# Recomputing the scatter one-hots of two attention passes instead of storing and loading them

## The chip, the core and the metric

One program runs on one core of a Trainium2 chip. TensorE (PE) multiplies, VectorE (DVE) and ScalarE (ACT) do elementwise work, GpSimd (POOL) issues the indexed row gathers, SyncE (SP) issues the other DMAs. The metric is the device time of one execution in microseconds (us), the median of several runs; lower is better.

## The reference

Four graph-network layers run one after the other on 3125 nodes of 64 features and 53125 edges that are sorted by destination. Each adds its input and normalises:

```python
x = _layernorm(x + _L0_gnn_ref(...))   # two GAT convolutions: 8 heads of 32, then 1 head of 64
x = _layernorm(x + _L1_gnn_ref(...))   # edge-filtered convolution
x = _layernorm(x + _L2_gnn_ref(...))   # two transformer convolutions, 2 heads of 64
x = _layernorm(x + _L3_gnn_ref(...))   # two weighted sums over edges, mixed by attention
```

The change touches the second GAT convolution (GAT2 below) and the two transformer convolutions (T1 and T2). T1 and T2 compute, for each edge, the dot product of a query row of its destination and the key row of its source, the softmax of these over the edges of one destination, and the weighted sum of value rows into the destination:

```python
alpha = jnp.einsum('ehc,ehc->eh', qi, kj) / jnp.sqrt(...)
amax = jax.ops.segment_max(alpha, dst, num_segments=n)
ex = jnp.exp(alpha - amax[dst])
a = ex / (jax.ops.segment_sum(ex, dst, num_segments=n)[dst] + 1e-16)
out = jax.ops.segment_sum(a[:, :, None] * vj, dst, num_segments=n).mean(axis=1) + x @ ws + bs
```

## The kernel before

The nodes are held as 25 blocks of 128. The sorted edges are cut into 440 steps of 128 edges, so that a step touches one block of destinations; 8 steps are a group, and there are 55 groups (`REAL`). One function, `attend`, runs every attention pass. Its work by group g:

- **Gather.** POOL issues eight indirect DMAs (L569), one for each step, each of 128 source rows.
- **Scores.** TensorE multiplies the turned one-hots of a group (row = destination, column = edge) with the node table, so that each edge gets its destination's row (L655, 24 bf16 matmuls a group in T1 and T2). VectorE multiplies those rows with the gathered ones (L851, two instructions) and, after the sums that stand between, reduces them to scores (L860).
- **Softmax** of a chunk of groups, in parts called 0 to 4 (L863 to L952), once the chunk's scores are there. The chunks have 15, 14, 11, 7, 5 and 3 groups.
- **Sums** of a group. ScalarE scales the gathered rows by the weights (L781, 16 instructions a group in T1 and T2, L791 in GAT2). TensorE multiplies each step's scatter one-hot (row = edge, column = destination, fp32, 128 by 128) with the step's scaled rows (L726). VectorE adds each product to the sums of its block (L1005), eight additions a group. Three PSUM banks hold products, so TensorE is at most three steps ahead of the additions (L724). The block's place is read from a table into registers by a load of eight numbers after each group (L336, called from L1035).

The order in which groups pass these stages is written out by one generator, `order` (L512 to L552), which every engine follows. A step of that order is: scores of g, a part of the softmax, then the sums of one or two older groups, then the reduction of g. It spreads the groups whose weights are ready over the steps until the next chunk is ready. From the second chunk on, steps with two groups of sums come first and steps with one group follow; in T1 and T2 there are ten steps with two groups (17, 31 to 33, 42 to 45, 49, 50), 27 with one, and eight groups after the last scores, a stretch called the tail here. In the first 17 steps there are no sums.

The scatter one-hots are made by comparing an index row with each edge's destination place (`compare_steps`, L342 to L351, L347 is the comparison, eight a group). In GAT2 VectorE makes them during the sums of the group before, after the fourth addition (L1006, L1007), and SyncE stores each to HBM (L616), 512 KB. T1 and T2 do not compare: SyncE loads each group's one-hots from there into two buffers (L581), each load behind the sums that free its buffer (L619), and TensorE waits for the load (L706). The turned one-hots are stored and loaded in the same way (L605, L578), and that is the same in both kernels.

Of the kernel before, what the change touches and what calls it, by code (L numbers as in the profile page):

```python
# [15 lines left out]
P = 128  # L16
# [6 lines left out]
G = 8  # L23
# [4 lines left out]
REAL = -(-STEPS // G)  # L28
# [13 lines left out]
F32 = mybir.dt.float32  # L42
# [14 lines left out]
def build(nc, a, out):  # L57

    with ExitStack() as ctx:
# [366 lines left out]
        def attend(table, H, tab, hid, chunks, first=None, keep=False, beside=None, last=None):  # L426
# [4 lines left out]
            dot = hid is None  # L431
# [5 lines left out]
            two = H < 8  # L437
# [16 lines left out]
            oh = view(arena, 0 if dot else at + SLOTS * G * P // 2, 2, G * P)  # L454
# [39 lines left out]
            gathered = [sem_take("gathered") for _ in range(8)]  # L494
            oh_in = [sem_take("onehots_in") for _ in range(2)]
            ohT_in = [sem_take("onehotsT_in") for _ in range(SLOTS)]
            oh_made, ohT_made, measured = sem_take("onehots_made"), sem_take("onehotsT_made"), sem_take("distances_made")
            oh_kept = [sem_take("onehots_kept") for _ in range(2)]
            ohT_kept = [sem_take("onehotsT_kept") for _ in range(SLOTS)]
# [57 lines left out]
            with nc.Block() as block:  # L557
# [17 lines left out]
                def _(sp):  # L575
# [3 lines left out]

                    def load_one(g):  # L580
                        sp.dma_start(oh[:, g % 2, :], onehot_dram[g]).then_inc(oh_in[g % 2], 16)  # L581

                    def load_flags(c):
# [11 lines left out]
                    load_flags(0)  # L595
                    if dot:
                        sp.wait_ge(parted, 1)
                        for g in range(2):
                            load_one(g)
                    for what, n in order():  # L600
                        if what == "scores":
# [5 lines left out]
                            if was >= 0 and was + SLOTS < REAL:  # L607
# [4 lines left out]
                                load_T(was + SLOTS)  # L612
                        if what == "sums" and keep:
                            s = n[0]
                            sp.wait_ge(oh_made, s + 1)
                            sp.dma_start(onehot_dram[s], oh[:, s % 2, :]).then_inc(oh_kept[s % 2], 16)  # L616
                        if what == "sums" and dot and n[0] + 2 < REAL:

                            sp.wait_ge(done, (n[0] + 1) * G)  # L619
                            load_one(n[0] + 2)  # L620
                        if what == "softmax" and n[1] == 3 and n[0] + 1 < len(chunks):
# [7 lines left out]
                    if keep:  # L629
                        for k in range(SLOTS):  # L630
                            sp.wait_ge(ohT_kept[k], 16 * len(range(k, REAL, SLOTS)))
                        for k in range(2):
                            sp.wait_ge(oh_kept[k], 16 * len(range(k, REAL, 2)))

                @block.tensor
                def _(pe):
# [66 lines left out]
                    def sums(s):  # L703

                        if dot:
                            pe.wait_ge(oh_in[s % 2], 16 * (s // 2 + 1))  # L706
                        else:
                            pe.wait_ge(oh_made, s + 1)
                        if s in starts and s:
# [120 lines left out]
                def _(dve):  # L830
# [123 lines left out]
                    def onehots(s):  # L954
                        if s >= 2:

                            dve.wait_ge(done, (s - 1) * G)
                            if keep:
                                dve.wait_ge(oh_kept[s % 2], 16 * (s // 2))
                        compare_steps(oh[:, s % 2, :].rearrange("p (j e) -> p j e", j=G), s * G).then_inc(oh_made, 1)  # L960

                    def messages_of(s):
                        if two and not dot:
                            onehots(s)
# [625 lines left out]

        onehot_dram = nc.dram_tensor("onehots", (REAL, P, G * P), F32).ap()
        onehotT_dram = nc.dram_tensor("onehots_turned", (REAL, P, G * P), BF16).ap()
# [575 lines left out]
```

## Time and profile before

The three timed runs gave 4076.15, 4082.19 and 4082.24 us.

| what | value |
|---|---|
| median of the runs | 4082.19 us |
| the profiled execution's own time | 4084.07 us |
| its span | 4082.2 us |
| PE matmul busy | 2375.3 us, 58% |
| DVE busy | 1992.6 us, 49% |
| ACT busy | 1778.7 us, 44% |
| POOL busy | 2542.6 us, 62% |
| DMA moved | 334.63 MB |
| one-hot loads in T1 and T2 | 110 of 512.0 KB |
| one-hot stores in GAT2 | 55 of 512.0 KB |

Busy time is the time in which an engine worked; register and semaphore instructions do not count. All shares are means over stages of different kinds: GAT2 runs from about 830 to 1436 us of the span, T1 from about 2150 to 2757, T2 from about 2779 to 3375. What a change in them is worth is read from the steps of those stages, with what each engine waited for, and not from the shares.

### The profile page before, as it was taken

Reading aid. Unit: us, or ns where it says so; the run is one execution under the profiler, and the core shown is the slowest. Engines: PE = TensorE matmul, PEld = TensorE weight load, DVE = VectorE, ACT = ScalarE, POOL = GpSimd, SP = SyncE. Lnnn points to the kernel's source line nnn. Section 1 sums busy time; section 2 is a strip of 40 time slices with the busy share of each in tenths; the row PEclk is TensorE's granted clock in tenths of the full one; section 3 lists DMA queues with packets and bytes.
Section 4 is the critical chain, followed back from the end, with each engine's and each line's share of the span. In section 5 each row is a group of like instructions: output and inputs, shape, how many; then the busy total and the mean of one; then the engine's idle time right before and its main releaser. Section 6 shows DMA issues by size and latency. Waiting matters only on the chain. (4 is left out here: it accounts for less than half of the span.)

```text
span 4082.2 us, 49393 instructions
## 1 busy us (share of the span) xinstructions
PE 2375.3 (58%) x11270; PEld 1842.5 (45%) x11270; DVE 1992.6 (49%) x6217; ACT 1778.7 (44%) x4575; POOL 2542.6 (62%) x2653
## 2 busy tenths in 40 slices
PE   4377777211566649888854467775477774333344
PEld 2244444101455627666643355564355553333332
DVE  3488888501355636555525345565345564111115
ACT  1355554122354429988820045560045562334431
POOL 0777773067777427777716777745777754777760
PEclk8677778655555555555555578875568785665656
DMA  2454552132554312222202233432234331111110
GB/s 80 135 145 137 143 139 73 35 98 74 144 147 139 122 42 56 52 52 52 50 9 64 61 110 122 127 110 59 58 108 130 122 114 31 27 27 27 27 23 8
DMA packets 251731, 334.63 MB, mean 82 GB/s; under 512 B 90295, under 2 KB 145465, under 8 KB 251464
## 3 DMA queue, kind: packets, MB, share of 16 engines
q1 hardware_dynamic: 159944, 199.58, 15.2%
q0 software_dynamic: 91520, 131.96, 13.8%
q8 instruction: 111, 1.82, 0.2%
q14 instruction: 156, 1.28, 0.1%
HBM read 278.21 MB, written 53.08 MB: 81 GB/s over the span
## 5 line engine op out<-in xcount | busy, mean ns | idle before, releaser
L569 POOL DMA_INDIRECT x_all<-table,src_i x1760 | 1693.1, 962 | 938.8 <-issue 531.1
L309 POOL DMA_INDIRECT x_all<-table,src_i x880 | 844.5, 960 | 464.1 <-issue 267.5
L726 PE MATMUL ps<-x_all,arena 128*128 128x272 f32 (+1 forms) x1760 | 569.1, 484 | 207.8 <-DVE arena L1005 114.4
L726 PEld LDWEIGHTS ps<-x_all,arena 128*128 128x128 f32 x1760 | 401.6, 290 | 346.4 <-DVE x_all L969 163.3
L781 ACT ACTIVATE work<-x_all,score 128x65 f32<-128x65 f32 x1760 | 430.1, 335 | 236.8 <-PE ps L726 194.6
L347 DVE TENSOR_SCALAR arena<-lane,dsel 128x128 f32<-128x128 f32 x1320 | 281.1, 300 | 450.6 <-PE ps L372 447.5
L726 PE MATMUL ps<-work,arena 128*128 128x130 f32 x1760 | 351.9, 354 | 203.3 <-DVE x_all L1005 171.9
L655 PE MATMUL ps<-arena 128*128 x2640 | 366.6, 267 | 169.7 <-DVE x_all L851 113.0
L726 PEld LDWEIGHTS ps<-work,arena 128*128 128x128 f32 x1760 | 295.8, 242 | 243.5 <-DVE x_all L1005 205.5
L372 PE MATMUL ps<-arena 128*128 128x128 f32 x880 | 203.8, 425 | 346.6 <-ACT arena L409 346.6
L655 PEld LDWEIGHTS ps<-arena 128*128 128x128 bf16 x2640 | 268.8, 102 | 273.7 <-issue 196.4
L409 ACT ACTIVATE arena<-x_all,score 128x64 f32<-128x64 f32 x880 | 216.0, 333 | 346.3 <-DMA x_all<-table,src_i 346.3
L372 PEld LDWEIGHTS ps<-arena 128*128 128x128 f32 x880 | 189.5, 327 | 362.2 <-issue 362.2
L1005 DVE TENSOR_TENSOR arena<-arena,ps 128x272 f32 (+1 forms) x880 | 282.4, 327 | 109.2 <-PE ps L726 82.6
L851 DVE TENSOR_TENSOR x_all<-ps,x_all 128x520 f32<-128x520 f32 x220 | 143.7, 695 | 359.1 <-DMA x_all<-table,src_i 263.8
L1005 DVE TENSOR_TENSOR x_all<-x_all,ps 128x130 f32 x880 | 238.6, 289 | 102.0 <-PE ps L726 69.1
L372 PE MATMUL ps<-x_all,arena 128*128 128x65 f32 x880 | 201.9, 421 | 98.4 <-DVE x_all L1815 97.0
L798 ACT COPY work<-ps 128x256 f32<-128x256 f32 (+13 forms) x32 | 11.2, 350 | 532.1 <-PE ps L668 532.1
L372 PEld LDWEIGHTS ps<-x_all,arena 128*128 128x128 f32 x880 | 191.8, 330 | 108.4 <-issue 108.4
L751 ACT ACTIVATE arena<-arena,minus_lane 128x1024 bf16<-128x1024 bf16 x110 | 125.1, 1137 | 216.9 <-DMA arena<-dst_in_block 216.9
L651 PE MATMUL ps<-arena 128*128 x880 | 111.7, 183 | 170.0 <-DVE x_all L845 124.0
L844 DVE TENSOR_REDUCE work<-ps 128x64 f32<-128x192 f32 (+1 forms) x110 | 29.5, 268 | 349.3 <-DMA x_all<-table,src_i 308.0
(300 smaller groups left out, 3318.8 us busy)
## 6 DMA issues: line engine op xcount, KB each, us to landing
arena<-onehots SPq DMA_DIRECT2D x110, 512.0 KB
x_all<-table,src_i POOLq DMA_INDIRECT x2640
arena<-dst_in_block SPq DMA_DIRECT2D x110, 256.0 KB, 3.6
onehots<-arena SPq DMA_DIRECT2D x55, 512.0 KB, 2.7
arena<-onehots_turned SPq DMA_DIRECT2D x110, 256.0 KB
onehots_turned<-arena SPq DMA_DIRECT2D x55, 256.0 KB, 3.3
arena<-ea_in SPq DMA_DIRECT2D x440, 32.0 KB
score<-flags SPq DMA_DIRECT2D x104, 32.0 KB
```

The source lines that it names most:

```text
L309: pool.indirect_dma_start(out=xa[:, n, 0:D], out_offset=None, in_=table, in_offset=bass.IndirectOffsetOnAxis(ap=src_i[:, n:n + 1], axis=0) ...
L347: last = V.tensor_scalar(onehots_of[:, j, :], lane[:, :], dsel[:, n0 + j:n0 + j + 1], None, ALU.is_equal)
L372: return nc.tensor.matmul(at[:, bass.ds(place, row.shape[1])], onehot, row, start=False, stop=False)
L409: last = nc.scalar.activation(messages[:, g % 2 * G + j, h * D:(h + 1) * D], xa[:, g * G + j, 0:D], ACT.Copy, scale=weight[:, g * G + j, h ...
L569: pool.indirect_dma_start(out=xr[:, n % (held * G), 0:width], out_offset=None, in_=table, in_offset=bass.IndirectOffsetOnAxis(ap=src_i[:, ...
L651: last = nc.tensor.matmul(ps[:, g % 2, j * 3 * H:(j + 1) * 3 * H], ohT[:, g % SLOTS, j * P:(j + 1) * P], node_rows, start=True, stop=True)
L655: last = nc.tensor.matmul(ps[:, j // 2, (j % 2) * 256:(j % 2) * 256 + F], ohT[:, g % SLOTS, j * P:(j + 1) * P], node_rows[:, k * F:(k + 1) ...
L726: nc.tensor.matmul(ps[:, STEP_BANK + n % BANKS, 0:W], oh[:, s % 2, j * P:(j + 1) * P], row, start=True, stop=True).then_inc(done, 1)
L751: nc.scalar.activation(ohT[:, g % SLOTS, :], ohT[:, g % SLOTS, :], ACT.Abs, bias=minus_lane[:, :]).then_inc(measured, 1)
L781: last = nc.scalar.activation(messages[:, s % 2, j, h * X1:(h + 1) * X1], xr[:, n % (held * G), :], ACT.Copy, scale=sc[:, n, h:h + 1])
L851: last = V.tensor_tensor(prod.rearrange("p (b j) (h x) -> p b j h x", j=2, h=H)[:, :, j], ps[:, 0:4, j * 256:j * 256 + F].rearrange("p b ( ...
L1005: V.tensor_tensor(at, at, ps[:, STEP_BANK + n % BANKS, 0:W], ALU.add).then_inc(summed, 1)
```

## The change

The scatter one-hots of T1 and T2 are no longer read from HBM. VectorE compares them anew, at the place in the additions where GAT2 does it. GAT2 no longer stores them. All that waited for those loads and stores goes too.

```diff
-                    def load_one(g):
-                        sp.dma_start(oh[:, g % 2, :], onehot_dram[g]).then_inc(oh_in[g % 2], 16)
...
-                    if dot:
-                        sp.wait_ge(parted, 1)
-                        for g in range(2):
-                            load_one(g)
...
-                        if what == "sums" and keep:
-                            s = n[0]
-                            sp.wait_ge(oh_made, s + 1)
-                            sp.dma_start(onehot_dram[s], oh[:, s % 2, :]).then_inc(oh_kept[s % 2], 16)
-                        if what == "sums" and dot and n[0] + 2 < REAL:
-
-                            sp.wait_ge(done, (n[0] + 1) * G)
-                            load_one(n[0] + 2)
...
                     def sums(s):
 
-                        if dot:
-                            pe.wait_ge(oh_in[s % 2], 16 * (s // 2 + 1))
-                        else:
-                            pe.wait_ge(oh_made, s + 1)
+                        pe.wait_ge(oh_made, s + 1)
...
                             dve.wait_ge(done, (s - 1) * G)
-                            if keep:
-                                dve.wait_ge(oh_kept[s % 2], 16 * (s // 2))
                         compare_steps(oh[:, s % 2, :].rearrange("p (j e) -> p j e", j=G), s * G).then_inc(oh_made, 1)
 
                     def messages_of(s):
-                        if two and not dot:
+                        if two:
                             onehots(s)
...
-        onehot_dram = nc.dram_tensor("onehots", (REAL, P, G * P), F32).ap()
```

The order on VectorE in T1, in the additions of one group and what follows. Additions are `TENSOR_TENSOR x_all<-x_all,ps`, `ISA` rows set the block's address. Before, from the fourth addition on:

```order
L1005 TENSOR_TENSOR x_all<-x_all,ps 128x130
L1005 ISA
L1005 TENSOR_TENSOR x_all<-x_all,ps 128x130
L1005 ISA
L1005 TENSOR_TENSOR x_all<-x_all,ps 128x130
L1005 ISA
L1005 TENSOR_TENSOR x_all<-x_all,ps 128x130
L1005 ISA
L1005 TENSOR_TENSOR x_all<-x_all,ps 128x130
L336 TENSOR_LOAD step_i
L860 TENSOR_REDUCE score<-x_all 128x16
```

And the same place of the changed kernel, where the addition is L981 and the reduction L838:

```order
L981 TENSOR_TENSOR x_all<-x_all,ps 128x130
L347 TENSOR_SCALAR arena<-lane,dsel 128x128 x8
L981 ISA
L981 TENSOR_TENSOR x_all<-x_all,ps 128x130
L981 ISA
L981 TENSOR_TENSOR x_all<-x_all,ps 128x130
L981 ISA
L981 TENSOR_TENSOR x_all<-x_all,ps 128x130
L981 ISA
L981 TENSOR_TENSOR x_all<-x_all,ps 128x130
L336 TENSOR_LOAD step_i
```

Eight comparisons stand between the fourth and the fifth addition, and the register load of the next group follows four additions after them. At the first group of a chunk eight more stand ahead of all additions, here at the second chunk of T1 (L829 is the product of the scores, L962 to L968 rescale the open block):

```order
L829 TENSOR_TENSOR x_all<-ps,x_all 128x4x130 x2
L347 TENSOR_SCALAR arena<-lane,dsel 128x128 x8
L962 TENSOR_SCALAR small<-ps 128x1
L963 TENSOR_TENSOR small<-ps,small 128x2
L968 ISA
L968 TENSOR_TENSOR x_all<-x_all,small 128x2x130
```

Over each of T1 and T2 VectorE gets 55 groups of eight comparisons. On the other four engines TensorE's, ScalarE's and GpSimd's orders stay as they are, and SyncE's loses the DMAs of the one-hots, so that in T1 the loads of the turned ones follow each other.

## Rows read from the trace of the kernel before

**Rows 1.** Busy time by stage: T1, T2 (columns: PE, PEld, DVE, ACT, POOL, clock, DMA, GB/s).

```profile
2150.00:2757.00 607.00, 385.93 (x2333) 307.31 (x2333) 323.51 (x776) 224.59 (x906) 421.53 (x440) 0.70 0.33 100
2785.00:3375.00 590.00, 381.64 (x2313) 304.51 (x2313) 322.13 (x770) 221.69 (x901) 417.55 (x436) 0.70 0.33 99
```

**Rows 2.** Timeline of POOL in T1 (start, duration, engine, line, what, idle before).

```profile
2691.54 0.94 POOL L569 DMA_INDIRECT x_all<-table,src_i  x1 [0.30 <-issue]
```

**Rows 3.** Waits of PE in T1, 2340 to 2757 (total us, times, longest).

```profile
PE ps L726 <- DMA arena<-onehots: 0.3, 1, 0.3
```

**Rows 4.** Waits of DVE in T1, 2350 to 2490: steps 17 to 30.

```profile
DVE x_all L851 <- DMA x_all<-table,src_i: 42.7, 11, 4.8
```

**Rows 5.** Waits of DVE in T1, 2490 to 2530: steps 31 to 34.

```profile
DVE x_all L851 <- DMA x_all<-table,src_i: 2.3, 1, 2.3
```

**Rows 6.** Waits of DVE in T1, 2530 to 2600: steps 35 to 41.

```profile
DVE x_all L851 <- DMA x_all<-table,src_i: 22.3, 6, 4.5
```

**Rows 7.** Waits of DVE in T1, 2600 to 2724: steps 42 to 53.

```profile
DVE x_all L851 <- DMA x_all<-table,src_i: 8.1, 4, 2.4
```

**Rows 8.** Timeline of DVE in T1: two groups, then a step with one.

```profile
2504.33 0.80 DVE L1005 TENSOR_TENSOR x_all<-x_all,ps 128x130 f32 x3
2505.32 0.81 DVE L1005 TENSOR_TENSOR x_all<-x_all,ps 128x130 f32 x3 [0.19 <-PE ps L726]
...
2507.39 0.81 DVE L1005 TENSOR_TENSOR x_all<-x_all,ps 128x130 f32 x3 [0.57 <-PE ps L726]
...
2523.25 1.31 DVE L851 TENSOR_TENSOR x_all<-ps,x_all 128x520 f32<-128x520 f32 x2 [1.72 <-PE ps L655]
...
2530.37 1.31 DVE L851 TENSOR_TENSOR x_all<-ps,x_all 128x520 f32<-128x520 f32 x2 [1.64 <-PE ps L655]
```

**Rows 9.** Timeline of DVE in T1: one group in a step that waits for gathers.

```profile
2409.19 0.79 DVE L1005 TENSOR_TENSOR x_all<-x_all,ps 128x130 f32 x3
2410.48 2.03 DVE L1005 TENSOR_TENSOR x_all<-x_all,ps 128x130 f32 x5 [0.50 <-PE ps L726]
```

**Rows 10.** Timeline of DVE in GAT2: a group of sums with its comparisons.

```profile
1279.84 0.22 DVE L1005 TENSOR_TENSOR arena<-arena,ps 128x66 f32 x1 [0.22 <-PE ps L726]
1279.98 1.66 DVE L347 TENSOR_SCALAR arena<-lane,dsel 128x128 f32<-128x128 f32 x8
1281.56 0.65 DVE L1005 TENSOR_TENSOR arena<-arena,ps 128x66 f32 x3
1282.68 0.22 DVE L1005 TENSOR_TENSOR arena<-arena,ps 128x66 f32 x1 [0.48 <-PE ps L726]
1284.69 0.67 DVE L1005 TENSOR_TENSOR arena<-arena,ps 128x66 f32 x3 [1.79 <-PE ps L726]
```

**Rows 11.** Register loads of DVE, L336, GAT2, 1000 to 1380 (ns min/median/max).

```profile
L336 DVEq TENSOR_LOAD <-step_i x46: 594/1657/2059, 1018.9 to 1374.3; - x46
```

**Rows 12.** The same in GAT2 after its last gather, 1380 to 1430.

```profile
L336 DVEq TENSOR_LOAD <-step_i x8: 718/1184/1191, 1381.7 to 1429.2; - x8
```

**Rows 13.** The same in T1, 2340 to 2760.

```profile
L336 DVEq TENSOR_LOAD <-step_i x54: 593/596/601, 2352.4 to 2751.8; - x54
```

**Rows 14.** Busy time in two stretches with two groups a step: T1, then GAT2.

```profile
2503.00:2523.00 20.00, 16.93 (x113) 12.95 (x112) 13.35 (x38) 14.94 (x63) 15.13 (x17) 1.00 0.48 159
1278.00:1302.00 24.00, 17.74 (x81) 15.72 (x80) 13.43 (x68) 10.42 (x29) 18.22 (x20) 0.50 0.52 159
```

**Rows 15.** Timeline of DVE in GAT2: its first addition, behind the first comparisons.

```profile
1014.63 0.22 DVE L1005 TENSOR_TENSOR arena<-arena,ps 128x66 f32 x1 [0.90 <-PE ps L726]
```

**Rows 16.** Timeline of DVE in T1: the tail's first, a late and its last additions.

```profile
2724.48 0.80 DVE L1005 TENSOR_TENSOR x_all<-x_all,ps 128x130 f32 x3
...
2749.59 0.80 DVE L1005 TENSOR_TENSOR x_all<-x_all,ps 128x130 f32 x3 [1.20 <-PE ps L726]
...
2755.99 0.29 DVE L1005 TENSOR_TENSOR x_all<-x_all,ps 128x130 f32 x1 [0.29 <-DVE x_all L1005]
```

**Rows 17.** Timeline of POOL in GAT2, a gather issued while DVE compares.

```profile
1085.52 1.07 POOL L569 DMA_INDIRECT x_all<-table,src_i  x1 [0.30 <-issue]
```

More of the change, by code:

```diff
@@ L494, in attend @@
             gathered = [sem_take("gathered") for _ in range(8)]
-            oh_in = [sem_take("onehots_in") for _ in range(2)]
             ohT_in = [sem_take("onehotsT_in") for _ in range(SLOTS)]
             oh_made, ohT_made, measured = sem_take("onehots_made"), sem_take("onehotsT_made"), sem_take("distances_made")
-            oh_kept = [sem_take("onehots_kept") for _ in range(2)]
             ohT_kept = [sem_take("onehotsT_kept") for _ in range(SLOTS)]
@@ L631, in _ @@
                             sp.wait_ge(ohT_kept[k], 16 * len(range(k, REAL, SLOTS)))
-                        for k in range(2):
-                            sp.wait_ge(oh_kept[k], 16 * len(range(k, REAL, 2)))
                 @block.tensor
```

## The prediction, made before the changed kernel was run

> **What bounds the kernel now.** I read the stages first, then the waits of VectorE stretch by stretch in T1, then its timeline in single steps, because the change adds work to VectorE alone. The two stages are alike in every column, 607 and 590 us, with VectorE busy a little over half [rows 1], so what T1 shows is taken twice. That share misleads: two regimes alternate. POOL issues a gather every 0.94 + 0.30 = 1.24 us [rows 2], a few more hundredths on the mean, so a group of eight lands every 10.0 us. In a step with one group of sums VectorE waits at its next product L851 for those rows: 42.7 us in 11 waits in steps 17 to 30 [rows 4], 22.3 us in 6 in steps 35 to 41 [rows 6]. In steps with two groups there are few such waits: 2.3 us in steps 31 to 34 [rows 5], 8.1 us in steps 42 to 53 [rows 7]. There a step is a loop of additions paced by TensorE's products and then TensorE's scores for the next step. A one-group step which has its data takes 2530.37 - 2523.25 = 7.12 us; 1.64 to 1.72 us of it is VectorE waiting for the scores [rows 8]. The reader is to see that a gather wait is not all free: about 1.6 us of each is also needed by the scores.
>
> **What is taken away.** TensorE waited 0.3 us in all of T1 for one-hots from HBM [rows 3], so the loads gone are worth nothing in T1 and T2. In GAT2 the store and its wait go. The step there with two groups is held by VectorE's own sequence [rows 10], which keeps its comparisons; less DMA traffic may shorten its register loads, from 0 to 7 us over the pass. I take 2 us, near the lower end, since gathers set the pace of most steps.
>
> **What is added, one group.** Eight comparisons stand after the fourth addition. In GAT2 the fifth addition starts 1281.56 - 1279.84 = 1.72 us after the fourth [rows 10]; additions in T1 are 0.07 us longer, so 1.79. TensorE has meanwhile run three products ahead, so the eighth addition follows the fifth by one turn of three: 0.99 us where TensorE is fast [rows 8], 1.29 where slow [rows 9]. First to eighth addition is then 0.99 + 1.79 + 0.99 = 3.77 us fast and 1.29 + 1.79 + 1.29 = 4.37 slow. Today it is 0.99 + 0.99 + 0.22 = 2.20 fast [rows 8] and 3.03 slow [rows 9]. A group costs 1.57 more if fast stays fast, 1.34 if slow stays slow, 2.17 if fast becomes slow. The granted clock was 1.00 (2.4 GHz) in the two-group steps of T1 and 0.50 (1.2 GHz) in those of GAT2, where VectorE's comparisons held TensorE back and it was busy 17.74 of 24 us [rows 14]. After the change T1's look like GAT2's, so a part may go slow. I take 1.35 us in the gather-paced stretches and 1.6 elsewhere, near the row of fast additions.
>
> **What is added, the register load.** The load L336 stands after each group. In T1, with no comparison ahead, its 54 took 593 to 601 ns [rows 13]. In GAT2, with comparisons ahead, the median of 46 is 1657 ns [rows 11], and 1184 after the last gather [rows 12]. At the group boundary that is a start 1284.69 - 1282.68 = 2.01 us after the last addition [rows 10], against 2507.39 - (2504.33 + 2.20) = 0.86 in T1 [rows 8]. So it costs 0 to 1.15 us, and I take 0.9 while gathers run and 0.6 in the tail. At the end of a step it lies beside the 1.6 us that the scores need; between two groups and in the tail it is in the open. The Trainium skill, "DMA: Bandwidth & Descriptors", section "Latency and other measured facts", gives a floor of about 600 ns for a `tensor_load`; T1's rows agree with it, GAT2's lie far above. By the page as the whole cost this part of the sum would be nothing, which is a rival below.
>
> **What is added, the start of a chunk.** Its first group is now compared ahead of all its additions, and TensorE waits for it: 1.65 us of comparisons, 0.90 us until the first product is there [rows 15]. I take 2.5, for four chunk starts in the steps and one in the tail.
>
> **The sum for T1.** Delay grows by what a step adds and shrinks by its free wait (gather wait less 1.6 us each), never below nothing.
> - Steps 17 to 30: 15 groups x 1.35, one boundary 0.9, one start 2.5, together 23.7 us; free 42.7 - 11 x 1.6 = 25.1 [rows 4]. Hidden, about 1 us carried on, as the free time does not lie evenly.
> - Steps 31 to 34: 7 x 1.6 + 3 x 0.9 + 2.5 = 16.4; free 2.3 - 1.6 = 0.7 [rows 5]. +15.7.
> - Steps 35 to 41: 7 x 1.35 = 9.5; free 22.3 - 6 x 1.6 = 12.7 [rows 6]. -3.2.
> - Steps 42 to 53: 18 x 1.6 + 6 x 0.9 + 2 x 2.5 = 39.2; free 8.1 - 4 x 1.6 = 1.7 [rows 7]. +37.5.
> - Tail: eight groups between 2724.48 and 2755.99, with nothing to wait for but TensorE and ScalarE [rows 16]. Seven have comparisons: 7 x (1.6 + 0.6) + 2.5 = 17.9, less about 2 for waits such as the 1.20 us that the longer sequence swallows. +15.9.
>
> Together 1 + 15.7 - 3.2 + 37.5 + 15.9 = 66.9 us. Gathers run on beside it, as 40 groups are held and the delay never reaches that far, so nothing else grows. T2 the same. 2 x 66.9 - 2 = +132 us on the profiled execution's 4084.1 gives 4216; its time lay 1.9 us above the median of the runs, so the median to expect is about **4214 us**.
>
> **Bounds.** Low: 1.34 a group, load at 0, chunk start 1.7 (comparisons alone). The stretches give, in their order, 0 carried, 7 x 1.34 + 1.7 - 0.7 = 10.4, then -3.3, then 18 x 1.34 + 3.4 - 1.7 = 25.8, and in the tail 7 x 1.34 + 1.7 - 2 = 9.1: 42 us a stage, 84 in all, 7 off for GAT2: 4159. High: 2.17 a group outside the gather-paced stretches, load 1.15, start 3: 7 x 2.17 + 3.5 + 3 - 0.7 = 21.0, -3.2, 18 x 2.17 + 6.9 + 6 - 1.7 = 50.3, tail 7 x (2.17 + 1.15) + 3 - 2 = 24.2, 1 carried: 93 a stage, 4268.
>
> **Rivals.**
> - *The load stays at 0.6 us* in T1 and T2, because what lengthens it in GAT2 is something else than comparisons. For: only GAT2 shows it. Against: those of GAT2's loads that had no comparison ahead are the row's minimum, 594 ns [rows 11]. The sum loses 0.9 x 9 + 0.6 x 7 = 12.3 a stage: 4214 - 25 = 4189.
> - *TensorE drops to 1.2 GHz* in the two-group steps and the tail, as in GAT2 [rows 14]: 32 groups x (2.17 - 1.6) = 18 a stage: 4214 + 36 = 4250.
> - *Comparisons starve the gathers.* The Trainium skill, "SBUF — State Buffer", section "Who interferes with whom", says that a `tensor_scalar` in a two-port mode takes the port pair that VectorE shares with GpSimd for its whole length. As a mechanism here: 1.65 us of blocked issue for each of 55 groups would add up to 91 us to the gathers of a stage, and with the tail 107, for 4294. Against: a gather issued beside GAT2's comparisons took 1.07 us for 0.94 [rows 17, 2], which is 0.13 a group and 7 us a stage, most of it behind the delay.
> - *All of it is hidden and less traffic helps*, the other side. VectorE's gather waits in T1, 42.7 + 2.3 + 22.3 + 8.1 = 75.4 us [rows 4 to 7], nearly equal 55 x 1.35 = 74, so if waits anywhere could pay for work anywhere, GAT2's 7 us would remain: 4075. It decides only if the gathers of a two-group step were late anyway; its rows say 2.3 us. Were half the delay so covered, the result is still slower.
>
> **How the numbers follow.** Forecast 0.55, short load 0.15, low clock 0.22, starved gathers 0.03, all hidden 0.03, and 0.02 for a change that is not what it says (a comparison dearer than GAT2's). A difference under 0.2% (8 us) can't be told from none here. Faster over 0.2%: 0.02; within: 0.02; slower: 0.96. The range reaches from 4165 to 4258: from a little above the low bound to a little below the high one, past the short load and the low clock.
>
> **What would show it.** In the changed profile: L347 with 2200 comparisons at about 300 ns; the gap between fourth and fifth addition near 1.8 us; loads L336 in T1 at 1.2 us or more; gather waits of T1 after step 30 nearly gone; the stages longer by 60 to 70 us each with the last gather of each at the same distance from its first; clock below 1.00 in two-group steps. The prediction is wrong if the gather waits are still there after step 42, if a two-group step takes under 13 us (10.0 plus 2 x 1.34), or if the gathers' pace changes.

## The result, and the profile after

The changed kernel took 4166.26 us in the median (4156.28 to 4170.22, four runs) where the kernel before took 4079.81 us (4076.15 to 4082.24, four runs on the same chip): a ratio of 1.0204, 95% interval 1.0186 to 1.0223, so 2% slower. The prediction had 4214 us, a range of 4165 to 4258 and 0.96 on slower. The sign was right and the time lies at the lower edge of the range; 132 us were expected and 86 came. A third of the price was not there, and that is what the experiments below look for. The profiled execution of the changed kernel took 4166.46 us.

The page of the changed kernel: span, busy time, granted clock in 40 slices, the packets of all DMAs, and the comparisons (line, engine, operation, count, busy us, mean ns, idle before).

```profile
span 4164.6 us, 50054 instructions
PE 2443.6 (59%) x11270; PEld 1893.5 (45%) x11270; DVE 2158.0 (52%) x7097; ACT 1780.0 (43%) x4575; POOL 2539.5 (61%) x2653
PEclk8677778555555555555555666665567665565566
DMA packets 227976, 248.15 MB, mean 60 GB/s; under 512 B 87655, under 2 KB 142825, under 8 KB 227704
L347 DVE TENSOR_SCALAR arena<-lane,dsel 128x128 f32<-128x128 f32 x2200 | 469.3, 299 | 449.8 <-PE ps L372 446.0
```

The change did what it says: 2200 comparisons of 299 ns, 86 MB less moved. VectorE's busy time grew from 1992.6 to 2158.0 us and POOL's did not grow. The next table has what shares can't show: the length of each stage, from the first gather of a stage to the first of the next, as the timelines of POOL give them (us). Where two more kernels of the experiments help to tell a real difference from one between executions, they stand beside it.

| stage | before | after | GAT2's half undone | no one-hots in T |
|---|---|---|---|---|
| GAT2 | 671.0 | 666.8 | 670.1 | 666.9 |
| between GAT2 and T1 | 660.9 | 657.8 | 656.3 | 655.7 |
| T1 | 617.0 | 664.5 | 659.7 | 617.7 |
| T2 | 632.4 | 677.9 | 676.9 | 632.8 |
| after T2 | 670.5 | 666.3 | 670.5 | 666.6 |

T1 grew by 47.5 us and T2 by 45.5, in place of 66.9 each. GAT2 gained 4.2 where 2 were forecast, and all kernels without a store there show 666 to 669 us. The stages that the change doesn't touch moved by 3 and 4 us from one execution to the next, also between kernels alike in them, so they are no effect. T1 and T2 themselves move too: three executions with the same code in them took 664.5, 659.7 and 663.7 us in T1 and 677.9, 676.9 and 677.3 in T2 (the changed kernel and the first two experiments below).

Where VectorE waited in T1, the answers to [rows 4 to 7] (line 829 is line 851 of before, 636 is 655, total us, times, longest): steps 17 to 30, then 31 to 34, 35 to 41, and from 42 to the first groups of the tail.

```profile
DVE x_all L829 <- DMA x_all<-table,src_i: 16.0, 6, 3.9
DVE x_all L829 <- PE ps L636: 11.3, 7, 1.9
...
DVE x_all L829 <- PE ps L636: 6.0, 4, 1.8
...
DVE x_all L829 <- PE ps L636: 9.8, 6, 1.9
...
DVE x_all L829 <- PE ps L636: 14.4, 11, 1.6
```

After step 30 no wait for a gather is left; 22.3 us of them stood in steps 35 to 41 before [rows 6]. The timeline of VectorE in T1 answers to [rows 8] (line 981 is line 1005 of before, the additions):

```profile
2502.42 0.79 DVE L981 TENSOR_TENSOR x_all<-x_all,ps 128x130 f32 x3
2503.71 0.29 DVE L981 TENSOR_TENSOR x_all<-x_all,ps 128x130 f32 x1 [0.50 <-PE ps L704]
2503.92 1.67 DVE L347 TENSOR_SCALAR arena<-lane,dsel 128x128 f32<-128x128 f32 x8
2505.51 0.79 DVE L981 TENSOR_TENSOR x_all<-x_all,ps 128x130 f32 x3
2506.80 0.29 DVE L981 TENSOR_TENSOR x_all<-x_all,ps 128x130 f32 x1 [0.50 <-PE ps L704]
2507.65 0.81 DVE L981 TENSOR_TENSOR x_all<-x_all,ps 128x130 f32 x3 [0.56 <-PE ps L704]
```

The fourth addition starts at 2503.71 and the fifth at 2505.51, 1.80 us later; 1.79 had been worked out. Behind the comparisons VectorE waits 0.50 us for TensorE again. First to eighth addition take 2506.80 - 2502.42 = 4.38 us, what the prediction had for a group at the low clock (4.37); another group, from 2516.54 to 2520.42, takes 3.88, near its 3.77 for the high one. At the boundary between two groups it waits 0.56, as before [rows 8], and not the 1.79 us of GAT2 [rows 10].

The register loads of VectorE (ns min/median/max), in GAT2 over the stretch of [rows 11], and in T1, to [rows 13]:

```profile
L336 DVEq TENSOR_LOAD <-step_i x47: 593/597/977, 1019.8 to 1379.0; - x47
L336 DVEq TENSOR_LOAD <-step_i x54: 593/596/606, 2351.2 to 2793.4; - x54
```

This is the surprise. In T1 the loads now stand behind comparisons and are as short as ever. In GAT2, where the comparisons are as they were and only the store is gone, the median fell from 1657 [rows 11] to 597 ns.

The granted clock (third number from the end; before it PE, PEld, DVE, ACT, POOL busy) of the changed kernel in two stretches of T1 with two groups in a step, in GAT2's, and in T1's tail:

```profile
2501.00:2529.00 28.00, 22.54 (x115) 18.16 (x114) 19.60 (x70) 16.13 (x67) 21.06 (x23) 0.68 0.17 46
2618.00:2659.00 41.00, 31.21 (x170) 24.80 (x169) 29.33 (x105) 23.63 (x97) 31.10 (x33) 0.71 0.18 47
1278.00:1302.00 24.00, 19.96 (x91) 17.70 (x91) 14.21 (x72) 11.57 (x30) 18.21 (x20) 0.50 0.31 73
2747.00:2790.00 43.00, 28.07 (x120) 23.75 (x120) 32.57 (x134) 29.30 (x121) 0.00 (x0) 0.60 0.00 1
```

and of the kernel before in the same stretches of T1:

```profile
2501.00:2529.00 28.00, 23.61 (x159) 17.96 (x158) 18.28 (x50) 20.45 (x86) 21.30 (x23) 1.00 0.47 155
2618.00:2659.00 41.00, 33.86 (x230) 25.56 (x229) 27.51 (x76) 25.66 (x106) 30.94 (x34) 0.95 0.47 155
2725.00:2757.00 32.00, 22.54 (x132) 18.61 (x132) 22.22 (x84) 25.84 (x107) 0.00 (x0) 0.92 0.29 100
```

The clock now changes between 2.4 and 1.2 GHz in all three stretches of T1 (0.68, 0.71 and 0.60), where it had been at 2.4 for all or nearly all of the time (1.00, 0.95 and 0.92).

### The profile page after: what moved, and what is told of

Its sections match the earlier page's. It is cut to its first block and busy times, and to the rows that moved or that the text cites. A ratio compares the mean times of both kernels' runs of the same rounds, so it can differ in the third digit from the quotient of the medians.

```text
span 4164.6 us, 50054 instructions
## 1 busy us (share of the span) xinstructions
PE 2443.6 (59%) x11270; PEld 1893.5 (45%) x11270; DVE 2158.0 (52%) x7097; ACT 1780.0 (43%) x4575; POOL 2539.5 (61%) x2653
## 5 line engine op out<-in xcount | busy, mean ns | idle before, releaser
L347 DVE TENSOR_SCALAR arena<-lane,dsel 128x128 f32<-128x128 f32 x2200 | 469.3, 299 | 449.8 <-PE ps L372 446.0
L704 PE MATMUL ps<-x_all,arena 128*128 128x272 f32 (+1 forms) x1760 | 559.9, 479 | 208.6 <-DVE arena L981 108.6
L704 PE MATMUL ps<-work,arena 128*128 128x130 f32 x1760 | 422.2, 395 | 195.0 <-DVE x_all L981 180.7
L704 PEld LDWEIGHTS ps<-work,arena 128*128 128x128 f32 x1760 | 343.4, 275 | 256.5 <-DVE x_all L981 242.6
L981 DVE TENSOR_TENSOR arena<-arena,ps 128x272 f32 (+1 forms) x880 | 281.4, 326 | 99.9 <-PE ps L704 73.5
L981 DVE TENSOR_TENSOR x_all<-x_all,ps 128x130 f32 x880 | 235.7, 286 | 104.3 <-PE ps L704 91.6
L829 DVE TENSOR_TENSOR x_all<-ps,x_all 128x520 f32<-128x520 f32 x220 | 143.6, 694 | 278.4 <-DMA x_all<-table,src_i 145.1
```

The costliest lines, as they stand in the source:

```text
L347: last = V.tensor_scalar(onehots_of[:, j, :], lane[:, :], dsel[:, n0 + j:n0 + j + 1], None, ALU.is_equal)
L704: nc.tensor.matmul(ps[:, STEP_BANK + n % BANKS, 0:W], oh[:, s % 2, j * P:(j + 1) * P], row, start=True, stop=True).then_inc(done, 1)
L829: last = V.tensor_tensor(prod.rearrange("p (b j) (h x) -> p b j h x", j=2, h=H)[:, :, j], ps[:, 0:4, j * 256:j * 256 + F].rearrange("p b ( ...
L981: V.tensor_tensor(at, at, ps[:, STEP_BANK + n % BANKS, 0:W], ALU.add).then_inc(summed, 1)
```

## The experiments

Each kernel is the changed kernel with one edit, so "the changed kernel" is what it is held against; its stages T1 and T2 took 664.5 and 677.9 us, and those of the kernel before 617.0 and 632.4. Every run was timed beside the kernel before on its own chip. On the chips of the first eight that took 4080 us, on that of the next three 4092 and of the last 4083, so ratios are compared. To compare with a total that was expected, the ratio times 4080 is given.

### What makes the register load long

**GAT2's half undone.** Stores and the comparisons' wait for them are back in GAT2; T1 and T2 compare.

```diff
+                        if what == "sums" and keep:
+                            s = n[0]
+                            sp.wait_ge(oh_made, s + 1)
+                            sp.dma_start(onehot_dram[s], oh[:, s % 2, :]).then_inc(oh_kept[s % 2], 16)
...
+                            if keep:
+                                dve.wait_ge(oh_kept[s % 2], 16 * (s // 2))
```

> The changed kernel with GAT2's half undone: GAT2 stores its one-hots again and its comparisons wait for the stores, T1 and T2 still compare. Theory A (in GAT2 the register load behind the comparisons was long because the store was reading SBUF): GAT2's register loads have a median near 1.6 us again and the stage is about 4 us longer than in the changed kernel; T1 and T2 stay at 664 and 678 us with loads of 0.6 us, since nothing is stored there; total 4168 to 4174 us. Theory B (the length comes with something else of the kernel before, such as the order of its instructions or the chip's run): GAT2's loads are 0.6 us or T1's grow; total 4162 to 4168 us.

Measured: 4170.99 us, ratio 1.0224 (1.0207 to 1.0241). GAT2's loads, then T1's:

```profile
L336 DVEq TENSOR_LOAD <-step_i x46: 687/1733/1839, 1024.2 to 1379.5; - x46
L336 DVEq TENSOR_LOAD <-step_i x54: 593/596/604, 2357.0 to 2795.0; - x54
```

Long loads come back with the store, in the stage that has it and in no other, and GAT2 is 670.1 us again.

**The wait without the store.** A wait that is already met stands ahead of GAT2's comparisons.

```diff
+                            if keep:
+                                dve.wait_ge(gathered[s % 8], 16 * G * (s // 8 + 1))
```

> The changed kernel with one more wait ahead of GAT2's comparisons, on a semaphore that DMAs increment and that is already there (the gather of the same group), and no store. Theory A: GAT2's register loads stay at 0.6 us, total as the changed kernel, 4164 to 4168 us. Theory B (the extra wait is the cause): loads of 1.2 to 2.1 us in GAT2, the stage 4 us longer, total 4168 to 4172 us.

Measured: 4169.33 us, ratio 1.0220 (1.0202 to 1.0238); GAT2 666.8 us. Its loads:

```profile
L336 DVEq TENSOR_LOAD <-step_i x46: 593/597/923, 1022.0 to 1373.6; - x46
```

The total lies in theory B's range, but the loads are short and the stage is as short as in the changed kernel, and these are what the theories differ in. The wait is not the cause: theory B falls.

**The store without the wait, in T1 and T2 too.**

```diff
+            quiet = view(arena, 3250 if dot else 10400, 1024)
...
+                        if what == "sums" and two:
+                            s = n[0]
+                            sp.wait_ge(oh_made, s + 1)
+                            sp.dma_start(onehot_dram[s], quiet).then_inc(oh_kept[s % 2], 16)
```

> The changed kernel plus a store of 512 KB for every group in GAT2, T1 and T2, read from a part of SBUF that nobody writes in the stage (4 KB of each partition, as the one-hots), so VectorE waits for none of these stores; the output is not touched. Theory A (traffic of the store lengthens the register load): loads of 1.2 to 2.1 us wherever the store is in flight, in GAT2 and now also in T1 and T2, median over 1 us in GAT2; T1 and T2 grow by up to the 12.3 us each that the prediction had put there, total 4172 to 4195 us. Theory B (the extra wait ahead of the comparisons made the load long): loads stay near 0.6 us in all three stages, total 4164 to 4170 us. Theory C (it needs the store of the very tile that VectorE writes): also 0.6 us; the run with GAT2's half undone would then still show long ones.

Measured: 4204.07 us, ratio 1.0309 (1.0290 to 1.0329). GAT2's loads, then T1's:

```profile
L336 DVEq TENSOR_LOAD <-step_i x45: 735/1436/2109, 1025.5 to 1373.5; - x45
L336 DVEq TENSOR_LOAD <-step_i x54: 594/1152/1791, 2357.3 to 2812.2; - x54
```

and VectorE in T1 around a boundary between two groups (990 is the line of the additions here):

```profile
2512.90 0.79 DVE L990 TENSOR_TENSOR x_all<-x_all,ps 128x130 f32 x3
2513.88 0.29 DVE L990 TENSOR_TENSOR x_all<-x_all,ps 128x130 f32 x1 [0.19 <-PE ps L713]
2515.86 0.81 DVE L990 TENSOR_TENSOR x_all<-x_all,ps 128x130 f32 x3 [1.70 <-PE ps L713]
```

Theory A stands, and theory C falls with B: a store out of a part of SBUF that nobody writes lengthens VectorE's register load in all three stages. Whether the reading of SBUF or the writing of HBM does it was not told apart. The boundary waits 1.70 us in place of 0.56, 1.14 more, where GAT2's rows had promised 1.15. T1 took 676.2 us and T2 692.3, which is 11.7 and 14.4 more; the prediction had priced long loads at 12.3 a stage. Its price was about right. Its condition, comparisons ahead, was not.

### What the comparisons cost, and what the loads had been worth

**Neither loads nor comparisons.**

```diff
-                        if two:
+                        if two and (not dot or s < 2):
                             onehots(s)
...
-                        pe.wait_ge(oh_made, s + 1)
+                        pe.wait_ge(oh_made, min(s + 1, 2) if dot else s + 1)
```

> The changed kernel, where T1 and T2 neither load one-hots nor compare them, except for the first two groups, whose one-hots are used for all later ones, so that the sums there are not the reference's. Theory A (the cost is the comparisons alone, and the loads that went were worth nothing): T1 and T2 take the 617 and 632 us of the kernel before within 3 us, total 4070 to 4078 us. Rival (the loads that went gave something back that the comparisons hide, by leaving the gathers or TensorE's weight loads undisturbed): T1 and T2 5 us or more shorter than before, total under 4066 us.

Measured: 4073.87 us, ratio 0.9989 (0.9978 to 1.0000); T1 617.7 us, T2 632.8. Theory A: the 110 loads of 512 KB were worth nothing in T1 and T2, and the whole growth is the comparisons. Of the 6 us under before, 4 are GAT2's.

**Half of them.**

```diff
-                        compare_steps(oh[:, s % 2, :].rearrange("p (j e) -> p j e", j=G), s * G).then_inc(oh_made, 1)
+                        some_of = range(0, G, 2) if dot and s >= 2 else range(G)
+                        for j in some_of:
+                            last = V.tensor_scalar(oh[:, s % 2, j * P:(j + 1) * P], lane[:, :], dsel[:, s * G + j:s * G + j + 1], None, ALU.is_equal)
+                        last.then_inc(oh_made, 1)
```

> The changed kernel with four comparisons for each group of T1 and T2 in place of eight (the first two groups whole; later the odd tiles keep older one-hots, so the sums there are not the reference's). Theory A (each comparison stands on the path at its own time, once the gathers no longer pace): T1's and T2's growth over the kernel before is halved, 92.8 to about 46 us, total 4116 to 4124 us. Rival D (a fixed price for breaking the row of additions, with TensorE drained and its clock down): less than a third comes back, total 4136 us or more. Rival E (the first part of each group's comparisons is hidden in waits): more than 60% comes back, total under 4110 us.

Measured: 4105.78 us, ratio 1.0062 (1.0046 to 1.0079); T1 631.2 us, T2 648.2. The first four comparisons of a group cost 14.2 and 15.8 us a stage and the second four 33.3 and 29.7. So 68% of the growth of the two stages went with half of the work, and the total is rival E's. Its reason, that the first comparisons of each group are hidden in waits, does not hold everywhere. Growth of T1 over the kernel before, by the starts of the products (us); the last column is the next experiment:

| part of T1 | changed kernel | half of them | TensorE kept busy |
|---|---|---|---|
| a plain step with two groups, mean of six | +3.50 | +1.74 | +3.20 |
| steps 35 to 41 together | -6.2 | -6.0 | -6.0 |
| steps 47, 48, 52, 53 together | -0.9 | -2.5 | +0.2 |
| tail | +14.6 | +5.3 | +11.6 |

In the steps with two groups four comparisons cost 0.87 us a group and eight 1.75: half the work, half the price (T2: 1.81 a step for 3.59). What makes the whole more than proportional is that steps 35 to 41 give back 6 us whether four or eight comparisons delay them, that the steps with parts of the softmax gain, and that the tail grows by a third only (in T2 by half, 6.3 for 13.3). A fixed price for the interruption (rival D) would show the reverse.

**TensorE kept busy.** 14 matmuls whose results nobody reads stand where TensorE waits during the comparisons.

```diff
+                            if dot and j == G - 1 and s < REAL - 1:
+                                for _ in range(14):
+                                    nc.tensor.matmul(ps[:, 0, 384:510], parts[:, 0, 0:P], parts[:, 0, 0:126], start=True, stop=True)
```

> The changed kernel with 14 short bf16 matmuls of 126 columns on TensorE ahead of the last tile of each group of T1 and T2, where TensorE waits for the bank that VectorE empties only behind the comparisons; their results go to an unused place. Theory F (part of the growth is TensorE's clock, which fell from 1.00 and 0.95 to 0.68 and 0.71 in the stretches with two groups in a step): the granted clock there rises towards 1.0 and 8 to 25 us come back, total 4140 to 4158 us. Rival (the clock is no term, VectorE is the bound in those steps): clock up or not, the time stays within 5 us of 4166. Other side: the 14 matmuls delay TensorE by up to 0.8 us in each group, total up to 4200 us.

Measured: 4159.95 us, ratio 1.0199 (1.0182 to 1.0216); T1 659.1 us, T2 674.4. The stretches with two groups, and the tail:

```profile
2498.00:2526.00 28.00, 22.16 (x175) 17.34 (x175) 20.91 (x76) 15.77 (x64) 21.10 (x23) 1.00 0.25 55
2615.00:2656.00 41.00, 33.09 (x264) 25.62 (x263) 30.20 (x111) 23.67 (x96) 31.08 (x33) 1.00 0.22 49
2744.00:2787.00 43.00, 31.02 (x228) 26.50 (x228) 33.78 (x147) 30.06 (x123) 0.00 (x0) 0.88 0.00 1
```

The clock is back at 1.00, and the stages are 5.4 and 3.5 us shorter, 9 of 93 us at most: T1's 659.1 us is no shorter than the 659.7 of an execution with the same code in T1 and a low clock. The total came out above what theory F allowed, and its interval overlaps that of the changed kernel. Only in the tail do all three executions with a low clock lie apart from this one: it grew by 14.6, 15.0 and 15.3 us in T1 and by 11.6 here, and by 13.3, 14.2 and 14.8 in T2 and by 10.1 here. The matmuls take some time of their own, so the clock may be worth a little more; it is not the main part.

### Where the comparisons stand

**In pairs behind the first four additions.**

```diff
-                            if j == 3 and ahead is not None:
+                            if j == 3 and ahead is not None and not dot:
                                 messages_of(ahead)
+                            if dot and ahead is not None and j < 4:
+                                for i in (2 * j, 2 * j + 1):
+                                    last = V.tensor_scalar(oh[:, ahead % 2, i * P:(i + 1) * P], lane[:, :],
+                                                           dsel[:, ahead * G + i:ahead * G + i + 1], None, ALU.is_equal)
+                                if j == 3:
+                                    last.then_inc(oh_made, 1)
```

> The changed kernel with the eight comparisons of T1 and T2 taken apart: two behind each of the first four additions of a group in place of eight behind the fourth. Theory A (VectorE is busy without a gap there, so that where its work stands makes no difference): same as the changed kernel, 4160 to 4168 us. Rival (VectorE waits 0.2 to 0.5 us for TensorE between additions, and a pair of comparisons fits in, and TensorE's clock holds up as it is never drained): a third to a half of the 92.8 us comes back, total 4120 to 4140 us.

Measured: 4124.38 us, ratio 1.0110 (1.0093 to 1.0127); T1 641.6 us, T2 656.5. The same work in the same group of additions, and 42 us are back: theory A falls.

**Behind the reduction,** for the last group ahead of a step.

```diff
                         if what == "reduce" and dot:
                             reduce(n)
+                            while owed:
+                                onehots(owed.pop())
...
+                            late = dot and n[1] is not None and items[at_item + 1][0] == "reduce"
+                            if late:
+                                owed.append(n[1])
```

> The changed kernel with the comparisons of a step's last group ahead moved: in T1 and T2 they stand behind the reduction of the scores, where VectorE waits for TensorE's next scores, in place of behind the fourth addition; those between two groups of one step stay. Theory A (that wait of about 1.6 us is TensorE's own work and takes the comparisons in): about 1.3 us of each step from 31 on comes back, some 25 steps in a stage, 60 us in both, total 4100 to 4125 us. Rival (the wait shrinks as TensorE is late by the same amount, since its product and sums wait for these one-hots): total 4150 to 4168 us.

Measured: 4132.61 us, ratio 1.0121 (1.0105 to 1.0138); T1 645.5 us, T2 660.9. VectorE at the end of a step (838 is the reduction, 829 the next product):

```profile
2511.86 1.24 DVE L838 TENSOR_REDUCE score<-x_all 128x16 f32<-128x1040 f32 x1 [0.37 <-issue]
2513.01 1.65 DVE L347 TENSOR_SCALAR arena<-lane,dsel 128x128 f32<-128x128 f32 x8
2514.57 1.30 DVE L829 TENSOR_TENSOR x_all<-ps,x_all 128x520 f32<-128x520 f32 x2
```

No wait is left ahead of the product, where 1.6 us stood: the eight comparisons fit in whole, as theory A has it. Yet 34 us came back and not 60. The 60 counted all steps from 31 on, while those between 35 and 41 are paced by gathers and 47, 48, 52 and 53 had not grown, so these had nothing to give. A plain step with two groups gave back 1.26 us (3.50 to 2.24).

**Both.** 

> Both placements together in T1 and T2: a step's last group ahead is compared behind the reduction, the others two by two behind the first four additions of a group. Spread alone gave 42 us back, behind the reduction alone 34 us. Theory S (the two fill different waits of VectorE, those for the sums and those for the scores, so the gains add): 4166 - 76, total 4085 to 4096 us. Rival (once VectorE's wait for the scores is filled, a two-group step is bound by VectorE itself and what spreading gives is less): total 4097 to 4115 us.

Measured: 4115.6 us, ratio 1.0062 (1.0046 to 1.0077), or 4105 on 4080; T1 636.7 us, T2 649.8. The rival: of 76 us, some 60 came. The gains don't add.

**One behind each addition, and TensorE waits tile by tile.**

```diff
+                    def compare_tile(s, j):
+                        V.tensor_scalar(oh[:, s % 2, j * P:(j + 1) * P], lane[:, :],
+                                        dsel[:, s * G + j:s * G + j + 1], None, ALU.is_equal).then_inc(oh_made, 1)
...
+                            if dot and ahead is not None and not put_off:
+                                compare_tile(ahead, j)
...
-                        pe.wait_ge(oh_made, s + 1)
+                        pe.wait_ge(oh_made, s * G + 1 if dot else s + 1)
...
+                            if dot and j:
+                                pe.wait_ge(oh_made, n + 1)
```

> One comparison behind each of the eight additions of a group in T1 and T2, and TensorE waits for the one-hot of its own tile in place of the whole group's. Theory S (the longest waits for TensorE's sums stand at the end of a group and between two groups, 0.2 to 0.6 us each, and only there does a comparison cost nothing): 8 to 20 us under the run with pairs (4124), total 4104 to 4117 us. Rival (the waits only move, as TensorE is the slower of the two by as much): total 4120 to 4130 us.

Measured: 4094.36 us beside 4091.74, ratio 1.0005 (0.9995 to 1.0015), or 4082 on 4080: better than either theory. T1 622.9 us, T2 639.0. VectorE in a two-group step (991 is the addition, 935 the comparison), and TensorE's clock around it:

```profile
2506.14 0.28 DVE L991 TENSOR_TENSOR x_all<-x_all,ps 128x130 f32 x1
2506.34 0.40 DVE L935 TENSOR_SCALAR arena<-lane,dsel 128x128 f32<-128x128 f32 x1
2506.54 0.28 DVE L991 TENSOR_TENSOR x_all<-x_all,ps 128x130 f32 x1
2506.74 0.28 DVE L935 TENSOR_SCALAR arena<-lane,dsel 128x128 f32<-128x128 f32 x1
...
2515.61 1.30 DVE L831 TENSOR_TENSOR x_all<-ps,x_all 128x520 f32<-128x520 f32 x2 [1.80 <-PE ps L636]
```

```profile
2503.00:2531.00 28.00, 23.95 (x145) 17.48 (x144) 22.72 (x89) 18.53 (x77) 21.07 (x22) 1.00 0.22 56
```

A tile takes 2506.54 - 2506.14 = 0.40 us with its comparison. Without it TensorE gave three tiles in 0.99 us [rows 8], 0.33 each. So of the 0.20 us of a comparison only 0.07 shows, about 0.5 us in a group of eight, where the same eight in one row cost 1.75. TensorE is no longer held by three full banks for up to 1.4 us, and TensorE's clock is at 1.00 in this stretch. The run changes two things, where the comparisons stand and how finely TensorE waits for them; which gave how much was not told apart. Steps 32, 33, 43 to 45 take 10.8 to 11.1 us; before 10.0 to 10.4, in the changed kernel 13.2 to 14.1.

**Tile by tile, and behind the reduction.** 

> One comparison behind each addition where another group of the same step follows, with TensorE waiting tile by tile, and the eight behind the reduction for a step's last group ahead. Theory S (all comparisons now stand in waits of VectorE): T1 and T2 within 5 us of the 617 and 632 us of the kernel before, GAT2 4 us under it, total 4074 to 4086 us. Rival (in two-group steps VectorE has by then no wait left and its 1.4 us of work more for each group shows in part): total 4090 to 4105 us.

Measured: 4097.04 us, ratio 1.0015 (1.0006 to 1.0024), or 4086 on 4080; T1 624.3 us, T2 639.7. The total meets theory S at its edge, the stages miss its 5 us. Nothing is gained over tile by tile alone: TensorE now stands ready while eight comparisons run in a row again.

**The first group of a chunk ahead too.**

```diff
-                        if two:
+                        if two and (not dot or s == 0):
                             onehots(s)
...
-                            if dot and ahead is not None and not put_off:
-                                compare_tile(ahead, j)
+                            if dot and s + 1 < REAL:
+                                compare_tile(s + 1, j)
```

> The run with one comparison behind each addition and a wait tile by tile, where now also the first group of a chunk is compared ahead, behind the additions of the group before it (that is, of the chunk before, under waits for the gathers or for TensorE), in place of in one row of eight at the chunk's start. In the run without this the steps with a chunk's start still took 13.9, 14.1 and 13.7 us where the kernel before took 13.0, 12.7 and 12.3, and they are most of the 6 us by which each of T1 and T2 was longer. Theory G (the eight at a chunk's start are exposed, since TensorE has nothing else to do there): T1 and T2 within 3 us of 617 and 632 us, 4 to 5 us less each than in that run, and with GAT2's 4 us the total is 0.997 to 1.000 of the kernel before. Rival (what is left of the growth is VectorE's own time in steps with two groups): T1 and T2 stay 5 us longer or more, 1.0005 to 1.003 of the kernel before.

Measured: 4084.20 us beside 4083.38, ratio 1.0004 (0.9994 to 1.0013); T1 622.6 us, T2 637.3. The total lies between the two theories, just under the rival's; T1 and T2 are 5.6 and 4.9 us longer than before, which is the rival's. Theory G falls, since the steps with a chunk's start (12.2, 14.2 and 13.7 us; 13.9, 14.1 and 13.7 without this) gained in one place only. What is left, 5 us a stage, stands in the two-group steps, of which the six plain ones of T1 are still 0.85 us longer each than before, and in the tail (2.7 us), less what the steps between give back. No version that does the whole work beat the kernel before.

## Why the prediction was wrong in its size

By its own steps, for T1. Delays are the start of each step's product, counted from the stage's first gather, after less before.

| stretch | predicted | measured |
|---|---|---|
| steps 17 to 30 | +1 | -0.4 |
| 31 to 34 | +15.7 | +14.0 |
| 35 to 41 | -3.2 | -6.2 |
| 42 to 53 | +37.5 | +25.4 |
| tail | +15.9 | +14.6 |
| T1 | +66.9 | +47.5 |

- **The cost of a group: right.** 1.6 us were taken. The six plain steps with two groups (32, 33, 43, 44, 45, 50) grew by 3.50 us on the mean, 1.75 a group; the three with one group and their data there (34, 46, 51) by 1.54. With the clock held at 1.00 the six grew by 3.20, 1.60 a group.
- **The register load: wrong, 12.3 us a stage.** The step that failed is "In GAT2, with comparisons ahead, the median of 46 is 1657 ns". Two things stood ahead of those loads, comparisons and a store that reads SBUF, and the prediction gave the length to the first. The rival that kept the load at 0.6 us held in this; it had 0.15, and its 4189 us is still 23 above what was measured. Its "against" was a misreading: six of the loads of [rows 11, 12], 594 to 923 ns, had no packet of the 512 KB store in flight, and the others, 1181 ns or more, all had. Two of the six, at 1326.14 and 1374.30 us (861 and 923 ns), stood behind comparisons; of those with no comparison ahead only one was the minimum of 594. The packets of the DMA queue laid beside the loads would have told this beforehand. The undone half and the quiet store show it.
- **The start of a chunk: too dear, 2.5 us taken, 1.4 measured.** Steps 31, 42 and 49 grew by 4.90 us on the mean, less 3.50 for their two groups. For the three of them and the tail's start, if it is like them, that makes some 4 us a stage. That the comparisons run while TensorE still works for the step's other parts is only argued, and having them done ahead, in the last run, hardly shortened these steps.
- **The steps between, in 42 to 53: wrong, about 6 us a stage.** Steps 47, 48, 52 and 53, whose group stands beside parts of the softmax, were charged 1.6 us each. Their periods went 9.57 to 10.05, 10.47 to 9.56, 9.72 to 10.05 and 10.17 to 9.36: together 0.9 us less. In them VectorE had other waits than for gathers, and only those for gathers had been counted as free. Ahead of the products that end these four steps it waited 1.27, 2.27, 1.87 and 1.73 us before, the first for the scores and the third for nothing that the profile names, and 0.07, 1.33, 0.41 and 1.19 us after.
- **The free waits: right in kind.** Before step 31 nothing is carried on; after it no gather wait is left, and 35 to 41 gave back 6.2 us where 3.2 were forecast. Why it is more was not tested; with half of the comparisons they gave back 6.0.
- **The clock: right that a part goes slow, right that it is small.** From 1.00 and 0.95 to 0.68 and 0.71; keeping it up gave 9 us at most in both stages together, 6 to 7 of them in the tails, where the clock fell from 0.92 to 0.60. This fits the tail, which grew by 14.6 us where the prediction's terms without the load's 4.2 give 11.7. The rival of 4250 was too dear by its premise that all of it falls.
- **Gathers: right.** T1's last gather starts 554.4 us after its first before the change and 555.1 us after it, so nothing starved them. The 55 gathers of T1 that POOL issued almost wholly beside comparisons took 0.95 us on the mean, and the median of all 440 is 0.94. The rule of the Trainium skill ("SBUF — State Buffer", "Who interferes with whom") that stood behind the rival of starved gathers is not seen in these comparisons; whether they ran in the two-port mode that it speaks of, no trace here shows.
- **Loads that go are worth nothing in T1 and T2: right** (617.7 and 632.8 us without either). **GAT2:** 4.2 us for 2. The kernel with a store and no wait took 671.9, and that with a wait and no store 666.8, so it is the store's traffic and not the wait. Whether this reaches the stage by the loads or by the gathers was not told apart.

In sum 12.3 for the load, about 4 for the starts, 6 for the softmax steps and 3 for steps 35 to 41 make 25 us, where 19.4 are missing in T1. The dearer group, 1.75 for 1.6 in 32 groups, took about 5 back. The size of the load's term is shown by the runs; the split of the rest is read from one execution of each kernel and is good to a few us.

## What to carry to other kernels

Work put between the steps of two engines that pass tiles through a few banks costs by where it stands: in one row of 1.6 us it stops both, one piece for each tile it hid two thirds of itself, and 84 of the 86 us came back. When one stage has a slow instruction and another has not, list everything that differs, the DMAs in flight too, before the length is given to the neighbour in program order. And count as free every wait that the moved work can fill, for scores as well as for data, but look where the work stands: VectorE's wait of 1.6 us for the scores in the two-group steps stayed when the comparisons ran ahead of it, and was gone when they ran in it.

## What the runs showed of the hardware

- A register load of VectorE from SBUF took 593 to 606 ns, and a median of 1152 to 1733 ns in stages where 512 KB stores out of SBUF went on, with the one-hots or an untouched part of SBUF as the source. It grows with what is in flight: in GAT2 of the kernel before, 21 loads beside packets of this store alone took 1181 to 1376 ns, and 24 with 62 to 119 packets of the 256 KB transfers beside them 1602 to 2059. The floor of about 600 ns that the Trainium skill states ("DMA: Bandwidth & Descriptors", "Latency and other measured facts") agrees with the first number; the second is what a store in flight adds here.
- Loads into SBUF did not do it as far as the traces tell. Three register loads in T1 of the changed kernel had 70 to 118 packets of a 256 KB load in flight and took 595 to 598 ns. Of the 512 KB loads [rows 13] tells nothing: those of T1 were issued 0.15 to 0.26 us ahead of a register load, and their first packets began some 0.8 us after its start (the median), when it was over.
- 14 small bf16 matmuls in each of TensorE's waits of up to 1.4 us held the granted clock at 1.00 where it had been 0.68 (0.88 for 0.60 in the tail), and it mattered little, since VectorE was the one waited for.
- Comparisons of 128x128 are listed at about 0.3 us each (mean 299 ns) and follow each other every 0.20.
